# Transposing the probabilities and the heads in 64-row halves, in a fused graph-attention and feed-forward kernel

## The chip, the cores and the metric

The kernel runs on 1 core of one Trainium2 chip. The metric is the device time of one execution in microseconds (us). Its inputs and outputs are float32.

## The reference

`x` has 32 batches of 256 rows and 512 columns, `adj` is a 256 x 256 mask for each batch. Every batch goes through this (H = 8 heads of 64, weights 512 x 512, feed-forward width 2048):

```python
pe = relu(layernorm(x))
edges = layernorm(attn(pe Wq1, pe Wk1, pe Wv1, adj.T) + pe) * g1 + b1
nodes = layernorm(pe + attn(pe Wq2, edges Wk2, edges Wv2, adj)) * g2 + b2
out   = x + layernorm(nodes + gelu(nodes W1 + c1) W2 + c2) * g3 + b3
# attn: softmax(q k^T / 8, masked) v for each head; every projection has a bias
```

## The kernel before, in words

**Arithmetic.** To keep float32 accuracy, nearly every matmul is made of three: each operand is split into a high part (rounded to the fast format, on ScalarE or POOL) and a low part (the rest, mostly on VectorE), and `three` issues hi x hi, hi x lo, lo x hi (L834 to L836).

**Order of the work.** All engines walk the same hand-written schedule (`schedule`): a setup, then 64 halves, then the feed-forward part in 16 passes of 512 rows. A half is one attention (att 1 makes the edges, att 2 the nodes) of one batch. It has two quads of four heads (q = 0 and 1). In a quad TensorE does, in order (`half` under `block.tensor`):

1. `scores` of the four heads (L903). A head has 64 channels, so two heads run side by side in the two 64-row halves of the array, each into its own PSUM bank (`quad_ps`, one bank a head).
2. Projection pieces of a later half (`side_pieces`, place 0), three of them in a regular half.
3. `transpose_probs` for each of the four heads: four transposes of 128 x 128 into the head's bank (L911), each head after its own exponentials. Then `transpose_heads` for two pairs of heads of the quad before: two transposes a pair (L334) into `heads_ps`.
4. Projection pieces again (place 1: two or three of them), the weighting of the values for two heads (`weigh_values`, L928, L929), place 2, and for the other two heads.

In the second half (`is_second`) and the last halves there are fewer pieces, in the very last quads none.

ScalarE in a quad: moves head parts across partitions (`heads_across`, L314), takes the exponentials into `probs` (`exps`, L1041, two rows and two reads of the accumulator a head), splits of place 0 (`side_splits`), copies the transposed probabilities (`probs_hi`, L1049) and so on. VectorE: maxima of the masked scores (L1176), `heads_sum` (L324), splits (L1160), `probs_lo` (L1182) with `head_rows` (L342) after the first two of them, splits, row moments. Each waits on semaphores that count up over the whole run: `s_exp` by a head, `s_probs_t` by a head, `s_heads_t` and `s_rows_ps` by a pair of heads.

**The weights.** Six matrices come as 12 halves of 512 KB. SyncE loads them into six places; `weight_hi` on ScalarE (L1066) and `weight_lo` on VectorE (L1229) split them. Halves 8 to 11 (the e2n_k and e2n_v weights) are first multiplied by the gain of the first norm on VectorE (L1224), in place, after TensorE has multiplied the raw ones by that norm's bias (`bias_product`). In the kernel before, 6 and 7 are split in the quads of the first half, 8 to 11 all in the second quad of the second half: 8 and 9 ahead of `heads_across`/`heads_sum`, 10 and 11 behind them, then `biases` on VectorE. TensorE, ScalarE and the first projection of edges (`project`, side of batch 0) wait for `s_biases` 2. That projection has pieces j = 0 and 1 (transposes), 4, 5 (e2n_k), 6 and 7 (e2n_v); j = 6 waits for weight halves 10 and 11.

**The end.** In the feed-forward part VectorE adds the rows (`sums`, L1661), takes moments (`moments`, `spread`, L1640 to L1648) of the pass before, POOL takes the power (L1495), VectorE normalises (L1653), POOL multiplies by the gain (L1487) and adds to `xr` (L1490), SyncE stores. After the last pass the same steps follow one another with nothing beside them, over four tiles of 128 rows.

Of the kernel before, what the change touches and what calls it, by code (L numbers as in the profile page):

```python
# [62 lines left out]

SETUP_ORDER = [("w", 0), ("w", 1), ("g", 0), ("g", 1), ("w", 2), ("w", 3), ("g", 2), ("w", 4), ("g", 3), ("w", 5),
# [3 lines left out]
WEIGHTS_MID, WEIGHTS_END = (8, 9), (10, 11)  # L68

# [167 lines left out]
class Rows:  # L237
# [3 lines left out]
    def __init__(self, nc, ctx):  # L241
# [47 lines left out]
        self.s_rows_ps = sem("rows_transposed")  # L289
# [117 lines left out]
def attention_part(nc, x, adj, adj_t, w, columns, bv1_row, bv2_row, peeled_rows, node_rows, ff_columns, feed, late):  # L407


    with ExitStack() as ctx:  # L410
# [73 lines left out]
        s_w_scaled = sem("weights_scaled")  # L484
# [26 lines left out]
        s_probs_t = sem("probs_transposed")  # L511
# [317 lines left out]
        def _(pe_eng):  # L829
# [151 lines left out]
            def half(h):  # L981
                for q in range(QUADS):
# [31 lines left out]
        def _(act):  # L1014
# [44 lines left out]
            def weight_hi(n):  # L1059
                name = WEIGHTS[n // 2]  # L1060
                at, loads = w_place(n)
                if n < HALVES - 4:
                    act.wait_ge(s_stage[at], 16 * loads)
                else:
                    act.wait_ge(s_w_scaled, n - (HALVES - 4) + 1)
                act.activation(w_hi[name][:, CH * (n % 2):CH * (n % 2) + CH, :], stage[at], ACT.Copy)\  # L1066
                    .then_inc(s_w_hi, 1)
# [19 lines left out]
            def project(side):  # L1087
                if side.batch == 0:
                    act.wait_ge(s_biases, 2)
                for j in FIRST_EDGES_SPLITS if side.batch == 0 else BETWEEN_SPLITS:  # L1090
                    project_hi(side, j)
                    if side.batch == 0 and j == 5:
# [7 lines left out]
            def half(h):  # L1100
                for q in range(QUADS):
# [15 lines left out]
                    if h.is_second and q == 1:  # L1117
                        for n in WEIGHTS_MID:
                            weight_hi(n)
# [4 lines left out]
                    if h.is_second and q == 1:  # L1124
                        for n in WEIGHTS_END:
                            weight_hi(n)
# [16 lines left out]
        def _(dve):  # L1143
# [72 lines left out]
            def weight_lo(n):  # L1216
                name, (at, loads) = WEIGHTS[n // 2], w_place(n)
                if n >= HALVES - 4:
                    k = n - (HALVES - 4)
                    dve.wait_ge(s_stage[at], 16 * loads)  # L1220
                    dve.wait_ge(s_w_bias, k + 1)
# [4 lines left out]
                    last.then_inc(s_w_scaled, 1)  # L1226
                dve.wait_ge(s_w_hi, n + 1)
                s = (slice(None), slice(CH * (n % 2), CH * (n % 2) + CH), slice(None))
                dve.tensor_tensor(w_lo[name][s], stage[at], w_hi[name][s].bitcast(F32), ALU.subtract)\  # L1229
# [516 lines left out]
```

## Time and profile before

| | |
|---|---|
| median of 3 runs | 3335.25 us (3333.79 to 3335.47) |
| the profiled execution's own time | 3334.47 us |
| its span, first to last instruction | 3332.7 us |
| mean granted TensorE clock | 0.993 of full |
| busy: TensorE matmul | 3270.1 us, 98% |
| busy: weight load / VectorE / ScalarE / POOL | 2917.8 / 2269.2 / 1503.0 / 1492.3 us |
| matmuls (as many weight loads) | 21584 |

How to read it: PE is TensorE's matmuls, PEld its weight loads, which overlap them; DVE is VectorE, ACT ScalarE, SP SyncE. Matmuls are pipelined: one lasts longer than the distance to the next, so costs in a dense stretch are read from start to start. The attention part runs to about 1916 us, the feed-forward part from there on.

### The profile page before, as it was taken

Reading aid. Unit: us, or ns where it says so; the run is one execution under the profiler, and the core shown is the slowest. Engines: PE = TensorE matmul, PEld = TensorE weight load, DVE = VectorE, ACT = ScalarE, POOL = GpSimd, SP = SyncE. Lnnn points to the kernel's source line nnn. Section 1 sums busy time; section 2 is a strip of 40 time slices with the busy share of each in tenths; the row PEclk is TensorE's granted clock in tenths of the full one; section 3 lists DMA queues with packets and bytes.
Section 4 is the critical chain, followed back from the end, with each engine's and each line's share of the span. In section 5 each row is a group of like instructions: output and inputs, shape, how many; then the busy total and the mean of one; then the engine's idle time right before and its main releaser. Section 6 shows DMA issues by size and latency. Waiting matters only on the chain. (4 is left out here: it accounts for less than half of the span.)

```text
span 3332.7 us, 61423 instructions
## 1 busy us (share of the span) xinstructions
PE 3270.1 (98%) x21584; PEld 2917.8 (88%) x21584; DVE 2269.2 (68%) x5749; ACT 1503.0 (45%) x4136; POOL 1492.3 (45%) x1133
## 2 busy tenths in 40 slices
PE   8899999999999999999999899999999999999997
PEld 7799999999999999999999778888888888888886
DVE  6788888888888888888888854444444444444443
ACT  5566666666666666666666631111111111111110
POOL 1355555555555555555555433333333333333334
PEclk9899999999999999999999999999999999999999
DMA  3122322232232332232232251111111111111110
GB/s 125 47 74 71 79 75 74 74 74 74 74 74 71 77 77 74 74 73 75 74 74 72 57 163 51 51 51 50 50 50 50 50 39 37 42 45 44 44 51 26
DMA packets 521789, 217.49 MB, mean 65 GB/s; under 512 B 385472, under 2 KB 465344, under 8 KB 521536
## 3 DMA queue, kind: packets, MB, share of 16 engines
q1 hardware_dynamic: 521536, 214.24, 24.6%
q8 instruction: 144, 2.36, 0.3%
q14 instruction: 109, 0.89, 0.1%
HBM read 148.14 MB, written 66.06 MB: 64 GB/s over the span
## 5 line engine op out<-in xcount | busy, mean ns | idle before, releaser
L834 PE MATMUL proj_ps<-matrices 128*128 128x256 f32 (+1 forms) x2560 | 806.2, 315 | 7.8 <-DVE q_lo L1160 3.4
L836 PE MATMUL proj_ps<-matrices 128*128 128x256 f32 (+1 forms) x2560 | 781.5, 305 | 0.0
L835 PE MATMUL proj_ps<-matrices 128*128 128x256 f32 (+1 forms) x2560 | 781.0, 305 | 0.0
L1596 ACT ACTIVATE hid<-hid_ps,b_c 128x512 f32<-128x512 f32 x256 | 176.6, 690 | 1156.1 <-PE hid_ps L1539 1156.1
L1632 DVE CAST hid_hi<-hid 128x512 fp32r<-128x512 f32 x256 | 157.1, 614 | 712.4 <-ACT hid L1596 712.4
L834 PEld LDWEIGHTS proj_ps<-matrices 128*128 128x128 f32 x2560 | 489.5, 191 | 41.9 <-issue 9.3
L836 PEld LDWEIGHTS proj_ps<-matrices 128*128 128x128 f32 x2560 | 489.6, 191 | 22.1
L1041 ACT ACTIVATE probs<-quad_ps,neg_max 128x256 f32<-128x256 f32 x1024 | 468.7, 484 | 80.1 <-DVE neg_max L1176 71.2
L835 PEld LDWEIGHTS proj_ps<-matrices 128*128 128x128 f32 x2560 | 490.1, 191 | 16.3
L1176 DVE CUSTOM_DVE_ANT_0 quad_ps<-quad_ps,mask 128x256 f32<-128x256 f32 x1024 | 402.0, 458 | 12.7 <-POOL mask L742 8.7
L1537 PE MATMUL hid_ps<-z_t_hi,matrices 128*128 128x512 f32 x1024 | 399.2, 390 | 5.1 <-PEq L410 4.4
L1538 PE MATMUL hid_ps<-z_t_lo,matrices 128*128 128x512 f32 x1024 | 399.1, 390 | 0.0
L1539 PE MATMUL hid_ps<-z_t_hi,matrices 128*128 128x512 f32 x1024 | 398.9, 390 | 0.0
L1554 PE MATMUL out_ps<-matrices,hid_hi 128*128 128x512 f32 x1024 | 398.4, 389 | 0.0
L1555 PE MATMUL out_ps<-matrices,hid_hi 128*128 128x512 f32 x1024 | 398.4, 389 | 0.0
L1556 PE MATMUL out_ps<-matrices,hid_lo 128*128 128x512 f32 x1024 | 398.3, 389 | 0.0
L1495 POOL TENSOR_TENSOR rstd<-var,neg_half 128x4 f32<-128x4 f32 x16 | 16.3, 1018 | 792.2 <-DVE var L1648 792.2
L1182 DVE TENSOR_TENSOR probs_t_lo<-quad_ps,probs_t_hi 128x512 fp32r<-128x512 f32 x512 | 337.7, 680 | 3.2 <-ACT probs_t_hi L1049 3.2
L314 ACT ACTIVATE heads_part<-heads_ps 64x256 f32<-64x256 f32 x512 | 193.7, 378 | 278.5 <-DVE heads_t L324 182.0
L1049 ACT ACTIVATE probs_t_hi<-quad_ps 128x512 fp32r<-128x512 f32 x512 | 268.9, 652 | 2.3
L377 POOL TENSOR_SCALAR rows<-rows,row_mv,row_rstd 128x512 f32<-128x512 f32 x128 | 265.7, 2085 | 6.7
L1634 DVE TENSOR_TENSOR hid_lo<-hid,hid_hi 128x512 fp32r<-128x512 f32 x256 | 253.7, 991 | 8.8
(124 smaller groups left out, 6686.5 us busy)
## 6 DMA issues: line engine op xcount, KB each, us to landing
pe<-x SPq DMA_DIRECT2D x32, 512.0 KB, 3.6
pe_rows<-pe SPq DMA_DIRECT2D x32, 512.0 KB, 2.8
pe_again<-pe_rows SPq DMA_DIRECT2D x32, 512.0 KB, 3.8
node_rows<-rows SPq DMA_DIRECT2D x64, 256.0 KB, 2.9
z_blocks<-node_rows SPq DMA_DIRECT2D x64, 256.0 KB, 4.3
z<-node_rows SPq DMA_DIRECT2D x16, 1024.0 KB, 6.9
xr<-x SPq DMA_DIRECT2D x16, 1024.0 KB, 8.2
out<-xr SPq DMA_DIRECT2D x64, 256.0 KB, 2.0
```

What stands on the lines that cost most here:

```text
L834: mm(out, stat_hi, mov_hi, start=first, stop=False)
L835: mm(out, stat_hi, mov_lo, start=False, stop=False)
L836: return mm(out, stat_lo, mov_hi, start=False, stop=last)
L1041: last = act.activation(probs[:, u % QUAD, t, :], quad_ps[u % QUAD][:, t * N:(t + 1) * N], ACT.Exp, bias=neg_max[:, u % QUAD, t:t + 1], sc ...
L1176: last = dve.tensor_tensor_reduce(s, s, mask[h.slot][:, t, :], -SCALE, 3e38, ALU.add, ALU.min, neg_max[:, u % QUAD, t:t + 1])
L1182: dve.tensor_tensor(probs_t_lo[:, u % QUAD, :, :].rearrange("p t n -> p (t n)"), quad_ps[u % QUAD][:, :], probs_t_hi[:, u % QUAD, :, :].re ...
L1537: mm(o, feed.w1(0, d, f), z_t_hi[:, d, :], start=d == 0, stop=False)
L1538: mm(o, feed.w1(0, d, f), z_t_lo[:, d, :], start=False, stop=False)
L1539: last = mm(o, feed.w1(1, d, f), z_t_hi[:, d, :], start=False, stop=d == DC - 1)
L1554: mm(o, hid_hi[f % 2][:, s], feed.w2(0, f), start=f == 0, stop=False)
L1555: mm(o, hid_hi[f % 2][:, s], feed.w2(1, f), start=False, stop=False)
L1556: last = mm(o, hid_lo[f % 2][:, s], feed.w2(0, f), start=False, stop=f == FT - 1)
```

## The change

1. `transpose_probs` takes a quad and a phase. In phase 0 (`own` = 0) rows 0 to 63 of head 2p go to the bank of head 2p and rows 64 to 127 of head 2p+1 to the bank of head 2p+1; in phase 1 the other two combinations. Every transpose has 64 rows of the stationary operand, 128 columns of it, and a 64 x 64 piece of the identity as the moving one. Phase 0 waits for the exponentials of both heads of a pair, phase 1 for a new semaphore that phase 0 counts up; `s_probs_t` goes up by two heads at the end of a pair's phase 1.
2. The heads of the two pairs before are transposed likewise (`transpose_heads_halves`): the halves of a phase go to the two `heads_ps` banks, phase 0 after both pairs' sums. The feed-forward part keeps `transpose_heads` for the last two pairs.
3. Weight halves 8 to 11 lose their own scaling step: `weight_hi` scales as it copies (two operations), `weight_lo` scales and subtracts (two operations). 8 and 9 are split in quads 0 and 1 of the second half, `biases` follows 9 at once, 10 and 11 are split in the projection behind its splits 0 and 1.
4. The last pass ends tile by tile: sum, moments and variance of one tile at a time; tile 0 is finished by ScalarE and POOL, tiles 1 to 3 by two fused operations each on VectorE; SyncE waits for each tile's own semaphore.

```diff
+    def transpose_heads_halves(self, pe_eng, h, p, own):
+        if own:
+            pe_eng.wait_ge(self.s_first_heads, h.pos * QUADS + p // 2 + 1)
+        else:
+            pe_eng.wait_ge(self.s_heads_t, h.pos * PAIRS + p + 2)
+        for t in range(NT):
+            for a in range(2):
+                b, rows = a ^ own, slice(a * HD, (a + 1) * HD)
+                last = pe_eng.transpose(self.heads_ps[b][:, t * P + a * HD:t * P + (a + 1) * HD],
+                                        self.heads_t[b][rows, t * P:(t + 1) * P], self.ident[rows, rows])
+        if own:
+            last.then_inc(self.s_rows_ps, 2)
+        else:
+            last.then_inc(self.s_first_heads, 1)
...
-            def transpose_probs(h, u):
-                pe_eng.wait_ge(s_exp, h.head0 + u + 1)
-                for j in range(NT):
-                    for t in range(NT):
-                        last = tr(quad_ps[u % QUAD][:, j * N + t * P:j * N + (t + 1) * P],
-                                  probs[:, u % QUAD, t, j * P:(j + 1) * P], ident[:, :])
-                last.then_inc(s_probs_t, 1)
+            def transpose_probs(h, q, own):
+                for p in (2 * q, 2 * q + 1):
+                    if own:
+                        pe_eng.wait_ge(s_first_rows, h.pos * PAIRS + p + 1)
+                    else:
+                        pe_eng.wait_ge(s_exp, h.head0 + 2 * p + 2)
+                    for j in range(NT):
+                        for t in range(NT):
+                            for a in range(2):
+                                u, half_rows = (2 * p + (a ^ own)) % QUAD, slice(a * HD, (a + 1) * HD)
+                                first = j * N + t * P + a * HD
+                                last = tr(quad_ps[u][:, first:first + HD],
+                                          probs[half_rows, u, t, j * P:(j + 1) * P], ident[half_rows, half_rows])
+                    if own:
+                        last.then_inc(s_probs_t, 2)
+                    else:
+                        last.then_inc(s_first_rows, 1)
...
-                    for u in range(q * QUAD, (q + 1) * QUAD):
-                        transpose_probs(h, u)
-                    if q or h.before is not None:
-                        late.transpose_heads(pe_eng, h if q else h.before, (2 * q - 2) % PAIRS)
-                        late.transpose_heads(pe_eng, h if q else h.before, (2 * q - 1) % PAIRS)
+                    for own in range(2):
+                        transpose_probs(h, q, own)
+                        if q or h.before is not None:
+                            late.transpose_heads_halves(pe_eng, h if q else h.before, (2 * q - 2) % PAIRS, own)
...
# weight_hi (ScalarE), halves 8 to 11
+                    for c in range(CH):
+                        d = CH * (n % 2) + c
+                        last = act.activation(w_hi[name][:, d, :], stage[at][:, c, :], ACT.Copy,
+                                              scale=col["norm1_g"][:, d:d + 1])
# weight_lo (VectorE), halves 8 to 11
-                        last = dve.tensor_scalar(stage[at][:, c, :], stage[at][:, c, :],
-                                                 col["norm1_g"][:, d:d + 1], None, ALU.mult)
+                        last = dve.scalar_tensor_tensor(w_lo[name][:, d, :], stage[at][:, c, :], col["norm1_g"][:, d:d + 1],
+                                                        w_hi[name][:, d, :].bitcast(F32), ALU.mult, ALU.subtract)
# half (VectorE; ScalarE likewise with weight_hi)
+                    if h.is_second:
+                        weight_lo(WEIGHTS_IN_QUADS[q])
                     if h.is_second and q == 1:
-                        for n in WEIGHTS_MID:
-                            weight_lo(n)
+                        biases()
...
-                    if h.is_second and q == 1:
-                        for n in WEIGHTS_END:
-                            weight_lo(n)
-                        biases()
# project (VectorE; ScalarE likewise)
                     project_lo(side, j)
+                    if side.batch == 0 and j == 1:
+                        for n in WEIGHTS_END:
+                            weight_lo(n)
...
# last pass, VectorE
+                for t in range(RT):
+                    sum_of(r, par, t)
+                    tile_stats(t)
+                    tile_var(t)
+                    if t == BY_POOL:
+                        for u in range(BY_POOL):
+                            tile_shift(u)
+                for t in range(BY_POOL, RT):
+                    tile_gain(t)
+                for t in range(BY_POOL, RT):
+                    dve.wait_ge(l_gain, t - BY_POOL + 1)
+                    tile_out(t)
# last pass, POOL (BY_POOL = 1)
-                    power(r)
-                    finish(r, par)
+                    tile_power(0)
+                    tile_power(1)
+                    for t in range(BY_POOL):
+                        pool.wait_ge(l_norm, t + 1)
+                        pool.tensor_tensor(z[par][:, t, :], z[par][:, t, :], gain3[:, :], ALU.mult).then_inc(l_scaled, 1)
+                    tile_power(2)
+                    tile_power(3)
+                    for t in range(BY_POOL):
+                        pool.wait_ge(l_scaled, t + 1)
+                        pool.tensor_tensor(xr[par][:, t, :], xr[par][:, t, :], z[par][:, t, :], ALU.add)\
+                            .then_inc(l_final[t], 1)
```

`tile_gain` is one operation (z minus mean, times gain), `tile_out` another (times rstd, plus `xr`), both `scalar_tensor_tensor` over 128 x 512; `tile_shift` makes -mean * rstd for ScalarE's normalising of tile 0.

## Rows read from the trace of the kernel before

**Rows 1.** Busy time by stretch: the repeated turns of the attention part.
```profile
124.00:1845.00 1721.00, 1719.93 (x14326) 1625.42 (x14326) 1462.59 (x4413) 1160.09 (x3516) 948.31 (x742) 1.00 0.30 74
```
**Rows 2.** TensorE's timeline, one group of transposes (start us, length us, what).
```profile
1009.88 1.91 PE L911 MATMUL quad_ps<-ident,probs 128*128 128x128 f32 x16
1011.62 0.60 PE L334 MATMUL heads_ps<-ident,heads_t 128*128 128x128 f32 x4
1011.98 0.48 PE L834 MATMUL proj_ps<-matrices 128*128 128x512 f32 x1
```
**Rows 3.** TensorE's timeline into and out of the scores.
```profile
1003.69 0.28 PE L929 MATMUL heads_ps<-probs_t_lo,matrices 128*128 128x256 f32 x1
1003.89 0.39 PE L903 MATMUL quad_ps<-k_hi,q_hi 64*128 64x256 f32 x2
1004.12 0.28 PE L903 MATMUL quad_ps<-k_lo,q_hi 64*128 64x256 f32 x2
...
1005.31 0.28 PE L903 MATMUL quad_ps<-k_hi,q_lo 64*128 64x256 f32 x2
1005.51 0.39 PE L834 MATMUL proj_ps<-matrices 128*128 128x256 f32 x1
```
**Rows 4.** Weight loads: a group by form; then timelines (two loads at 85.20).
```profile
L911 PEld LDWEIGHTS quad_ps<-ident,probs 128*128 128x128 f32 x2048 | 232.1, 142 | 20.2 <-ACT probs L1041 11.7
...
1003.89 0.19 PEld L903 LDWEIGHTS quad_ps<-k_hi,q_hi 64*128 64x128 f32 x2
1005.51 0.19 PEld L834 LDWEIGHTS proj_ps<-matrices 128*128 128x128 f32 x1
1005.62 0.19 PEld L835 LDWEIGHTS proj_ps<-matrices 128*128 128x128 f32 x1
...
85.20 0.20 PEld L911 LDWEIGHTS quad_ps<-ident,probs 128*128 128x128 f32 x2
```
**Rows 5.** Three more groups' starts on TensorE; the last exponential of all four groups.
```profile
995.40 1.91 PE L911 MATMUL quad_ps<-ident,probs 128*128 128x128 f32 x16
1024.23 1.91 PE L911 MATMUL quad_ps<-ident,probs 128*128 128x128 f32 x16
1038.71 1.91 PE L911 MATMUL quad_ps<-ident,probs 128*128 128x128 f32 x16
...
994.98 0.24 ACT L1041 ACTIVATION_READ_ACCUMULATOR probs<-quad_ps,neg_max 128x1 f32 x1
1010.08 0.24 ACT L1041 ACTIVATION_READ_ACCUMULATOR probs<-quad_ps,neg_max 128x1 f32 x1
1024.94 0.24 ACT L1041 ACTIVATION_READ_ACCUMULATOR probs<-quad_ps,neg_max 128x1 f32 x1
1039.22 0.24 ACT L1041 ACTIVATION_READ_ACCUMULATOR probs<-quad_ps,neg_max 128x1 f32 x1
```
**Rows 6.** VectorE's timeline between the groups of 995.40 and 1009.88.
```profile
1003.92 0.88 DVE L1160 SCALAR_TENSOR_TENSOR q_lo<-proj_ps,n2e_q_b_col,q_hi 128x256 fp32r<-128x256 f32 x2 [0.45 <-ACT q_hi L1030]
```
**Rows 7.** TensorE's timeline, the last group of transposes.
```profile
1906.02 3.85 PE L911 MATMUL quad_ps<-ident,probs 128*128 128x128 f32 x16 [3.71 <-ACT probs L1041]
```
**Rows 8.** Timelines around the late weights.
```profile
106.73 1.11 PE L855 MATMUL proj_ps<-ident,rows 128*128 128x128 f32 x4 [11.99 <-DVE bias_parts L1263]
...
109.41 0.55 PE L834 MATMUL proj_ps<-matrices 128*128 128x256 f32 x1 [0.71 <-ACT matrices L1020]
...
92.67 1.06 ACT L1066 ACTIVATE matrices<-w_extra 128x1024 fp32r<-128x1024 f32 x1 [2.85 <-DVE w_extra L1224]
...
93.76 1.23 DVE L1229 TENSOR_TENSOR matrices<-w_extra,matrices 128x1024 fp32r<-128x1024 f32 x1 [1.13 <-ACT matrices L1066]
```
**Rows 9.** Timelines after the last matmul.
```profile
3312.42 2.73 DVE L1661 TENSOR_TENSOR z<-out_ps,z 128x512 f32<-128x512 f32 x4 [1.52 <-PE out_ps L1556]
3319.25 3.81 DVE L1653 TENSOR_SCALAR z<-z,mv,rstd 128x512 f32<-128x512 f32 x4 [1.20 <-POOL rstd L1495]
...
3325.36 4.91 POOL L1490 TENSOR_TENSOR xr<-xr,z 128x512 f32<-128x512 f32 x4
```

More of the change, by code:

```diff
@@ L68 @@
 WEIGHTS_MID, WEIGHTS_END = (8, 9), (10, 11)
+WEIGHTS_IN_QUADS = {0: 8, 1: 9}
 W_PLACES = 6
@@ L1061, in weight_hi @@
                 at, loads = w_place(n)
+                act.wait_ge(s_stage[at], 16 * loads)
                 if n < HALVES - 4:
[L1063 removed]
+                    last = act.activation(w_hi[name][:, CH * (n % 2):CH * (n % 2) + CH, :], stage[at], ACT.Copy)
                 else:
[L1065 to L1067 removed]
+                    for c in range(CH):
+                        d = CH * (n % 2) + c
+                        last = act.activation(w_hi[name][:, d, :], stage[at][:, c, :], ACT.Copy,
+                                              scale=col["norm1_g"][:, d:d + 1])
+                last.then_inc(s_w_hi, 1)
             def setup():
@@ L1216, in weight_lo @@
             def weight_lo(n):
[L1217 to L1221, printed above, removed]
+                name, at = WEIGHTS[n // 2], w_place(n)[0]
+                dve.wait_ge(s_w_hi, n + 1)
+                if n < HALVES - 4:
+                    s = (slice(None), slice(CH * (n % 2), CH * (n % 2) + CH), slice(None))
+                    last = dve.tensor_tensor(w_lo[name][s], stage[at], w_hi[name][s].bitcast(F32), ALU.subtract)
+                else:
                     for c in range(CH):
                         d = CH * (n % 2) + c
-                        last = dve.tensor_scalar(stage[at][:, c, :], stage[at][:, c, :],
-                                                 col["norm1_g"][:, d:d + 1], None, ALU.mult)
[L1226 to L1229, printed above, removed]
-                    .then_inc(s_w_lo, 1)
+                        last = dve.scalar_tensor_tensor(w_lo[name][:, d, :], stage[at][:, c, :], col["norm1_g"][:, d:d + 1],
+                                                        w_hi[name][:, d, :].bitcast(F32), ALU.mult, ALU.subtract)
+                last.then_inc(s_w_lo, 1)
             def setup():
@@ L1273, in project @@
                     project_lo(side, j)
+                    if side.batch == 0 and j == 1:
+                        for n in WEIGHTS_END:
+                            weight_lo(n)
                     if side.batch == B - 1:
@@ L1398, in feed_forward_part @@
         f_stored = [sem(f"out_stored{i}") for i in range(2)]
+        BY_POOL = 1
+        l_stats, l_mv, l_var = sem("last_stats_ready"), sem("last_means_ready"), sem("last_var_ready")
+        l_rstd, l_shift = sem("last_rstd_ready"), sem("last_shift_ready")
+        l_norm, l_gain = sem("last_rows_normalised"), sem("last_rows_gain")
+        l_scaled = sem("last_rows_scaled")
+        l_final = [sem(f"last_rows_done{t}") for t in range(RT)]
         def schedule(do_setup, do_pass, loop):
@@ L1463, in do_pass @@
                 for t in range(RT):
-                    sp.wait_ge(f_final, r * RT + t + 1)
+                    if last:
+                        sp.wait_ge(l_final[t], 1)
+                    else:
+                        sp.wait_ge(f_final, r * RT + t + 1)
                     hold(sp, f_passed["sp"])
@@ L1601, in do_pass @@
                         late.z_raw(act, r + 1, f - (FT - DC - 1))
+                if last:
+                    for t in range(BY_POOL):
+                        act.wait_ge(l_shift, t + 1)
+                        act.activation(z[par][:, t, :], z[par][:, t, :], ACT.Identity, bias=shift[:, t:t + 1],
+                                       scale=rstd[:, t:t + 1]).then_inc(l_norm, 1)
             schedule(setup, do_pass, act.Fori)
@@ L1684, in do_pass @@
                         rows_split(r + 1, c)
-                sums(r, par)
                 if last:
-                    moments(r, par)
-                    spread(r)
-                    normalise(r, par)
+                    finish(r, par)
+                else:
+                    sums(r, par)
             schedule(setup, do_pass, dve.Fori)
```

48 lines of the change are left out of this document (35 added, 13 removed).

## The prediction

> **What bounds the kernel now.** I read first the table of stretches: from 124 to 1845 us, the 30 or so repeated turns of the attention part, TensorE is busy 1719.9 of 1721 us at full granted clock, VectorE 1462.6 us (85%), ScalarE 67% [rows 1]. So what TensorE is spared there comes off the end, up to the point where VectorE's or ScalarE's chains arrive late. Next I read TensorE's timeline around one group of transposes: 16 for four heads, 4 for the pairs before, from 1009.88 to about 1012.06, 2.18 us or 0.109 us each [rows 2]. Four such groups make a turn of 57.67 us (995.40 in one, 1024.23 and 1038.71 in the other half, rows 5), and 1721 / 57.67 = 29.8 turns. Then the timeline of the scores, the only work that already runs in 64-row halves [rows 3], the weight loads [rows 4], and the end of the exponentials [rows 5].
>
> **The transposes: what a pair will cost.** A full transpose is a load of 128 columns and a matmul of 128; now two half ones, of 64 rows each and into different banks, carry 64 moving columns each. In the scores two 64-row matmuls of 256 columns start together every 0.12 us (12 pairs from 1003.89 to 1005.51, less the two switches) [rows 3], and their two loads stand as one row of 0.19 us, as long as one alone [rows 4]: halves run side by side. Which of load and matmul sets today's 0.109 us? The load of a transpose lasts 0.142 us against 0.19 for an ordinary one, and where the queue had stood idle the second of two follows 0.06 us after the first (two loads in 0.20 us at 85.20), while ordinary ones follow after 0.11 (1005.51, 1005.62) [rows 4]. So the load takes 0.06, the matmul sets 0.109, and at half the columns it takes 0.055. No row shows a 64-row transpose; the bounds are 0.055 (matmul alone) and 0.12 us (two loads in turn). I take 0.06, the load, since the load rows are of this very operation.
>
> Around it comes a **change of mode**. Into the scores the gap is 0.20 instead of 0.12 and the next one 0.23: +0.08 and +0.11 (a load nobody hides); out of them the same, 1005.31 to 1005.51 and on [rows 3]. For a transpose the hidden load is 0.06. That is 0.15 us in and 0.20 out, paid by each group. The Trainium skill, "TensorEngine Tiling (Array Packing)", Key Properties, says that a change of tiling mode drains the engine; here the drain is the 0.08 to 0.09 us, already in the sum.
>
> **The wait that is added.** The first halves of the second pair of heads now wait for the exponentials of all four heads, after only 4 pairs of transposes (0.39 us after the old start, with the switch). Before, the fourth head came after 12 transposes (1.3 us). The last exponential ends, against the first transpose: 995.22 against 995.40 (-0.18), 1010.32 against 1009.88 (+0.44), 1025.18 against 1024.23 (+0.95), 1039.46 against 1038.71 (+0.75) [rows 2, 5]. From then 16 pairs are left, 0.96 us, and 0.20 to get out. With E that end, a group costs 0.39 + 0.96 + 0.20 = 1.55 us if E is early, and else E + 0.05 (a wait's latency, my estimate) + 0.06 + 0.96 + 0.20 = E + 1.27:
> - E = -0.18: 1.55 against 2.18, so 0.63 saved.
> - The group after it: TensorE comes 0.63 early, VectorE can't quite follow. It had 0.45 us of waiting left there (for ScalarE's q_hi, itself paced by TensorE) [rows 6]; but the transposed probabilities of the group before reach it some 0.2 later, as both halves must be through. E grows by 0.63 - 0.25 = 0.4 to 0.84: 2.11, 0.07 saved.
> - E = 0.95: this E hangs on TensorE's own weighting of values (heads, turned blocks, maxima follow it), so it stays: 2.22, 0.04 lost.
> - E = 0.75: 2.02, 0.16 saved.
> Together 0.82 us a turn, 24 us over 29.8 turns. The second halves wait for the first ones of the same pair, 6 pairs or 0.36 us back; a transpose lasts 1.91 - 15 x 0.109 = 0.27 us now [rows 2], some 0.22 with half the columns, and a wait 0.05, so this should just hide. The later hand-over to ScalarE (about 0.3 us) is covered in a turn by the projections before the weighting of values.
>
> That cover is missing in the first groups and in the last five, where the exponentials are late already (the last group starts with a wait of 3.71 us and spans 3.85 us) [rows 7]. There a late group ends 0.3 us later than now, and in about three the weighting waits 0.7 us more. I take 4 us lost. Transposes: **-20 us**.
>
> **The late weights.** TensorE stands idle 12.0 us before the first projection of edges (106.73), whose own matmuls begin at 109.41 [rows 8]. What it waits for is four weight halves on VectorE and ScalarE in turn: scale, copy (1.06 us on ScalarE), subtract (1.23 us on VectorE, waiting 1.13 for the copy) [rows 8], then five small ones. After the change the scaling rides on the other two; half 8 goes ahead into the first quad of the second half, 9 stays before the biases, 10 and 11 go behind the first splits of the projection, where nothing needs them for two projections (some 5.7 us). No row shows the fused forms: I take 1.2 us for each half on either engine, nearest to today's single operations; the ends are 1.06 (no dearer than ScalarE's one copy) and 2.1 (each of its two operations as long as that copy). Half 8 stands ahead of the maxima that the next transposes wait for: 1.2 lost. Half 9 and the biases leave TensorE some 1.1 us idle. 12.0 - 1.2 - 1.1 = 9.7: **-10 us** (-7 to -12). SyncE's loads keep their order; halves 10 and 11 free their places long before those are loaded again.
>
> **The last rows.** Now, from the sum of the first tile at 3312.42: sums, four moments, one power, normalising by 3323.06, then eight POOL operations to 3330.27, 2.4 us before the end [rows 9]. New: VectorE takes each tile through sum, moments, mean and variance, about 1.75 us (0.68 for the sum, by rows 9 as 2.73 / 4, nearly as much for the moments, the rest small ones with their waits; my estimate), so until 3319.6; then three tiles of gain and three of output with no POOL in them. No row shows them; an operation of this size takes 0.68 beside nothing (the sums) and 0.95 beside POOL (3.81 / 4) [rows 9]. POOL is busy only during the gains, so 0.85 and 0.65: 4.5 us, to 3324.1, and 2.4 to the end: 3326.5 against 3332.7, **-6 us** (-4 to -8). POOL's one tile (two operations of 1.2, from 4.91 / 4, after ScalarE's norm) is through before.
>
> **Sum.** 20 + 10 + 6 = 36 off the profiled execution's 3334.47 gives 3298.5; the median is 0.8 above that execution, so 3299 us.
>
> **Rivals.**
> A. *A pair costs 0.11 us, not 0.06.* Either the load is as long as an ordinary one or the two halves' loads take turns. For it: loads, not matmuls, would then pace the transposes, and only loads double in number. Against it: the 0.06 at 85.20. It decides from about 0.075 us a pair on. Price: early groups 0.64 + 1.76 + 0.20 = 2.60 (+0.42), the late one E + 0.16 + 1.96 = 3.07 (+0.89); 3 x 0.42 + 0.89 = 2.15 a turn, +64 over 29.8; about +12 in the first and last groups; with the -16 of the other two parts +60: 3395 us, slower. The Trainium skill, "TensorE: Matmul & The Clock Gate", LDWEIGHTS, speaks for this: a load's time goes with its columns whatever its rows, 128 at 1.2 GHz or 107 ns. Of rows the trace agrees (64-row loads 0.19 too), of the time for a transpose's load it does not.
> B. *The second halves' wait does not hide.* If each of its three waits shows 0.12 us (a load behind a wait isn't drawn ahead), 0.35 x 119 groups = +42: about 3341, no change or just slower. For it: 0.36 us of distance against some 0.27 leaves little.
> C. *The exponentials do not hold it up*, as VectorE follows TensorE and finds slack: 4 x 0.63 x 29.8 = 75, so 3334.5 - 75 + 4 - 16 = 3248. Against it: E is set by a chain of in-order work, and it is already over 0.39 in three groups of four.
> D. *The weights' stall moves instead of going*: if the fused operations are slow or the clock falls there, the part is worth 3, not 10: 3306, inside my range.
>
> **Chances.** Forecast with D 0.65, A 0.17, B 0.12, C 0.06. The forecast's own range, from the bounds (0.055 to 0.068 a pair: -35 to -5 for the transposes; weights and tail as given), is 3275 to 3318. To leave out no more than two in ten I go up to B: 3266 to 3340, leaving out A and C. A measurement of this kernel can tell 0.2% (6.7 us) from no change. Faster: the forecast, C and a little of B, 0.78; same: 0.05, from B; slower: A and the rest of B, 0.17.
>
> **What would show it.** Right: half transposes starting in twos every 0.06 us; groups of 1.5 to 2.2 us where they were 2.18; new waits of TensorE for the probabilities of 0.5 us in three of four groups; the 12.0 us gone down to about 1; the last sum to the end about 14 us. Wrong: twos 0.11 apart (A), a gap before each second-half block (B), groups of 1.55 throughout (C), or a projection that waits for the probabilities' low parts in the repeated turns.

## The result, and the profile after

The changed kernel takes 3309.86 us in the median of four runs (3302.87 to 3316.26), the kernel before in the same comparison 3335.36 us (3333.79 to 3338.58). The ratio is 0.9921, 95% interval 0.9909 to 0.9932: 25.5 us faster, beyond the 0.2% that this kernel's measurement tells apart. Forecast were 3299 us and a range of 3266 to 3340. The profiled execution is the fastest of the four, 3302.87 us, 31.6 below that of the kernel before. The four runs spread over 13 us, where those of the kernel before spread over 5; the experiments show why.

TensorE's timeline of one repeated turn, its four groups of transposes (start us, length us, what; in brackets what the engine waited for):

```profile
917.52 0.28 PE L855 MATMUL proj_ps<-matrices 128*128 128x256 f32 x1
917.73 0.72 PE L940 MATMUL quad_ps<-ident,probs 64*128 64x64 f32 x16
918.29 0.29 PE L350 MATMUL heads_ps<-ident,heads_t 64*128 64x64 f32 x4
918.41 0.67 PE L940 MATMUL quad_ps<-ident,probs 64*128 64x64 f32 x16
918.92 0.29 PE L350 MATMUL heads_ps<-ident,heads_t 64*128 64x64 f32 x4
919.14 0.39 PE L853 MATMUL proj_ps<-matrices 128*128 128x256 f32 x1
...
932.28 0.46 PE L940 MATMUL quad_ps<-ident,probs 64*128 64x64 f32 x8 [0.19 <-ACT probs L1072]
...
945.77 0.46 PE L940 MATMUL quad_ps<-ident,probs 64*128 64x64 f32 x8
946.69 0.46 PE L940 MATMUL quad_ps<-ident,probs 64*128 64x64 f32 x8 [0.46 <-ACT probs L1072]
...
961.16 0.46 PE L940 MATMUL quad_ps<-ident,probs 64*128 64x64 f32 x8 [0.37 <-ACT probs L1072]
```

Read the first group: the second halves, 8 pairs, take from 918.41 to 918.92, 0.51 us or 0.064 a pair, the first halves of the heads, 2 pairs, 0.12 us, and the whole group 1.41 us (917.73 to 919.14) where [rows 2] has 2.10. In the other three a block of eight ends, and the next waits for the exponentials. The switch into the mode costs 0.09 us (0.21 from the matmul before, instead of 0.12). The four groups take 1.39, 1.80, 2.07 and 1.81 us (medians over the turns, from the first half transpose to the next work), 2.10 each before.

The waits of TensorE and of VectorE (us in all, times, longest), then two lines of the view of one tile, that of the stored edges (the issues' length in ns, smallest, median, largest; the landings):

```profile
PE quad_ps L940 <- ACT probs L1072: 48.5, 98, 4.6
PE proj_ps L853 <- DVE matrices L1184: 4.1, 4, 1.1
...
DVE turned L1247 <- DMA blocks<-edge_rows: 7.2, 9, 1.2
DVE turned L1247 <- DMA blocks<-pe_rows: 1.1, 4, 0.4
```

```profile
L617 SPq DMA_DIRECT2D blocks<-edge_rows x120: 557/673/2482, 138.2 to 1794.6; - x120
...
DMA to landing us min/median/max: 2.6/3.0/4.7
```

The first line is the forecast new wait; some 30 us of it are in the regular turns (0.19 + 0.46 + 0.37, 29.5 times). The 7.2 us of the third line were not forecast: in nine turns VectorE waits for the finished edges to come back from memory. In the kernel before it never waited for them, though their landings varied as much there; the same line of its view:

```profile
DMA to landing us min/median/max: 2.6/2.9/4.5
```

One late turn, the worst, on SyncE's queue, VectorE and TensorE:

```profile
1044.70 1.22 SPq L625 DMA_DIRECT2D edge_rows<-rows  x2
1048.35 2.76 SPq L617 DMA_DIRECT2D blocks<-edge_rows  x4
...
1101.46 1.21 SPq L625 DMA_DIRECT2D edge_rows<-rows  x2
1106.90 2.77 SPq L617 DMA_DIRECT2D blocks<-edge_rows  x4
```

```profile
1112.06 0.71 DVE L1247 STREAM_TRANSPOSE turned<-blocks 128x512 f32<-128x512 f32 x1 [1.22 <-DMA blocks<-edge_rows]
```

```profile
1118.26 0.46 PE L940 MATMUL quad_ps<-ident,probs 64*128 64x64 f32 x8 [1.36 <-ACT probs L1072]
...
1120.25 0.41 PE L854 MATMUL proj_ps<-matrices 128*128 128x256 f32 x1
...
1122.50 0.28 PE L854 MATMUL proj_ps<-matrices 128*128 128x256 f32 x1
```

From the store to the loads it takes 3.65 us in an ordinary turn (1044.70 to 1048.35) and 5.44 here. So VectorE turns the blocks 1.22 us late, its maxima stand behind that, and TensorE's next group waits 1.36 us, where 0.46 is usual. After this stop the same matmuls take 0.41 instead of 0.28 us for some 3 us: the granted clock of 1115 to 1120 is 0.87 and of 1120 to 1125 0.79, in the ten us on one side and the five on the other 1.00. From this group to the next it takes 16.89 us (1116.44 to 1133.33), from the same group one turn earlier to its next 14.56 (1059.39 to 1073.95): 2.3 us more. Two parts make it up. Two other late turns have the same wait of 1.36 us (groups at 1345.59 and 1517.52) and keep a granted clock of 1.00; they take 15.46 us. So 0.9 us is the late transfer, and the other 1.4 the lower clock, which in the repeated turns of this trace appears only here. The longer distances in all the late turns together make about 8 us.

The late weights and the last rows. TensorE ahead of the first projection of edges; one fused half on ScalarE and on VectorE; then, in a fence of their own, the rows after the last matmuls:

```profile
98.47 1.03 PE L874 MATMUL proj_ps<-ident,rows 128*128 128x128 f32 x8
100.63 0.36 PE L853 MATMUL proj_ps<-matrices 128*128 128x256 f32 x1 [1.13 <-DVE matrices L1184]
...
78.29 1.33 ACT L1100 ACTIVATE matrices<-w_extra,norm_g_col 128x512 fp32r<-128x512 f32 x2
82.52 1.41 DVE L1259 SCALAR_TENSOR_TENSOR matrices<-w_extra,norm_g_col,matrices 128x512 fp32r<-128x512 f32 x2
```

```profile
3286.51 0.69 DVE L1718 TENSOR_TENSOR z<-out_ps,z 128x512 f32<-128x512 f32 x1 [1.52 <-PE out_ps L1610]
3288.27 0.69 DVE L1718 TENSOR_TENSOR z<-out_ps,z 128x512 f32<-128x512 f32 x1
...
3293.56 3.07 DVE L1745 SCALAR_TENSOR_TENSOR z<-z,mv,gain 128x512 f32<-128x512 f32 x3
...
3296.56 2.07 DVE L1750 SCALAR_TENSOR_TENSOR xr<-z,rstd,xr 128x512 f32<-128x512 f32 x3
```

The wait of 11.99 us in [rows 8] is gone; 1.13 stand at the projection itself, where 0.71 stood before. From the first tile's sum to the end (3301.1) it is 14.6 us; before it was 20.3.

The time between the profiled executions thus divides: up to the first regular turn -9.6 us; then 29.5 turns, -18.9; then the last groups, lasting 2.7 us longer (so -25.8 in all at the start of the last group); the rows at the end -5.7.

### The profile page after: what moved, and what is told of

Its sections match the earlier page's. It is cut to its first block and busy times, and to the rows that moved or that the text cites. A ratio compares the mean times of both kernels' runs of the same rounds, so it can differ in the third digit from the quotient of the medians.

```text
span 3301.1 us, 66534 instructions
## 1 busy us (share of the span) xinstructions
PE 3214.6 (97%) x24140; PEld 2821.5 (85%) x24140; DVE 2266.7 (69%) x5751; ACT 1507.4 (46%) x4141; POOL 1486.1 (45%) x1130
```

## The experiments

The theory: the exponentials' end (E, counted from a group's first transpose) sets what a group costs, and VectorE's list sets E; with less slack in that list, the transfer of the edges, store and load, is on the path in some turns. Rivals: the transposes gave less because of their own cost or of the clock; the shares of the three parts are other than the trace seems to say.

**Each part by itself, and the edges early.** Three kernels take one part of the change each (the diff ahead of the prediction, cut to that part). The fourth is the changed kernel without its wait for the stored edges: it loads other rows of the same size in their place, so it leaves out that the second attention works on the edges just made. Its edit:

```
-                    sp.wait_ge(s_edge_stored, side.batch * 16 * NT)
-                    src = edge_rows[:, :]
+                    src = peeled_rows[side.batch * N:(side.batch + 1) * N, :]
```

> The kernel before with the transposes in halves alone (late weights and last rows as before). Theory (each part by itself, with what the changed kernel's trace shows): a regular turn 57.67 -> about 56.75 us, 29.5 turns = -27; some 8 us given back in sporadic turns in which VectorE's turning of edge blocks waits for the transfer of the stored edges; some 3 to 4 lost in the first and last groups: -16 +- 4, so about 3319, ratio 0.995. TensorE still stands about 12 us idle ahead of the first projection of edges, and the time from the last sum of the first tile to the end is still about 20 us. Rival 1 (the transposes gained what I forecast and more, -20 to -24, and the other two parts gave less than the trace seems to say): 3311 to 3315. Rival 2 (the transposes gave nearly nothing over the whole, most came from weights and rows): above 3326.

> The kernel before with the late weights of the change alone (halves 8 to 11 at their new places, scaling fused into ScalarE's copy and VectorE's subtraction; transposes and last rows as before). Theory: TensorE's 12.0 us of idle time ahead of the first projection go down to some 1 to 2, half 8 ahead of VectorE's maxima costs 1 to 2 of it: -10 +- 1.5, about 3325, ratio 0.997. Rival (the stall moves to another projection, since halves 10 and 11 come late): -3 or less, 3332 or more, with a new wait of TensorE behind the second projection.

> The kernel before with the last rows of the change alone. Theory: the first tile's sum to the end takes 14.6 us where it takes 20.3: -5.7 +- 0.5, about 3329.5, ratio 0.9983. Rival (in the changed kernel part of this was the end of the attention part being earlier): -3 or less.

> The changed kernel, except that the loading of edge blocks doesn't wait for the stored edges of its own batch: it reads the rows of the peeled edges that lie in memory from the start, so the attention beyond the first edges works on other edges than the reference's. Instructions, sizes and numbers of transfers are the same. Theory (in some turns the chain store, landing, load, landing is late, VectorE's turning of the blocks waits 0.3 to 1.2 us for it, and the next group's exponentials are late by as much): the waits of the turning for the loaded rows (7.2 us in 9) go to about 0, all turns take 56.75 us, and the whole comes out 6 to 10 us below the changed kernel: about 3300, ratio to the kernel before 0.9895 to 0.990, with runs that differ by 3 us rather than by 13. Rival 1 (the sporadic late turns come from something else, such as the granted clock or TensorE's own queue): no change against the changed kernel, 3308 +- 4, and its spread stays. Rival 2 (the gain stops at the next limit): waits of the turning gone, but the turns where they were just as late for another reason, -3 or less.

Measured (kernel before: 3334.89 us):

| | median us (range) | ratio (95%) | against before |
|---|---|---|---|
| transposes alone | 3327.26 (3324.89 to 3330.74) | 0.9977 (0.9968 to 0.9986) | -7.6 |
| late weights alone | 3322.63 (3321.94 to 3323.44) | 0.9963 (0.9949 to 0.9976) | -12.3 |
| last rows alone | 3330.18 (3328.71 to 3333.31) | 0.9986 (0.9977 to 0.9995) | -4.7 |
| changed, edges early | 3295.18 (3294.01 to 3295.53) | 0.9879 (0.9864 to 0.9894) | -39.7 |

The three add up to 24.6 of the change's 25.5; with runs that spread over 6 us in one kernel and 13 in the other, so close a sum is partly luck. Up to the first regular turn the weights alone give -12.4 us in the profiles and the transposes alone +1.5, together -9.6, so 1.3 us are lost between them there. The last rows alone gained 4.7 where 5.7 were expected, though their stretch shortened as forecast (20.3 to 14.6 us): in that profile the stretch starts 2.0 us later than before, and why stays open.

The transposes by themselves fell short of my expectation (-16) and landed where the second rival stood (above 3326: they gave little, most came from weights and rows). As a statement of the shares this rival holds: 7.6 us against 12.3 + 4.7. What it leaves open is why, and the trace shows that: the wait for the edges is larger there:

```profile
PE quad_ps L939 <- ACT probs L1071: 51.8, 100, 4.5
...
DVE turned L1243 <- DMA blocks<-edge_rows: 12.9, 16, 1.5
```

Over the 29.5 turns this kernel gains 14.4 us; at 56.73 us a turn, the median with early edges, it would have gained about 27, so some 13 went back. With early edges the wait is gone, the runs agree within 1.5 us, and the time is 14.7 us below the changed kernel (by the ratios to the kernel before, 0.9921 and 0.9879, 14.0), more than the 6 to 10 that I expected from the profiled execution, the fastest of its four. Both rivals of that run are out: the lower clock in the worst turn came with its late transfer, and in this trace the granted clock is 1.00 through all the turns.

**Four edits that tell E's part from the transfers' part.** The turnings moved (in the changed kernel and, the same, in the kernel before; POOL's splitting of the turned blocks moves with them, behind the mask of the next half):

```
-                    if q == QUADS - 1 and h.att == 2 and h.turn is not None:
-                        turn_blocks(h.turn)
+                    if q == 0 and h.att == 1 and h.side is not None and not h.side.by_pe:
+                        turn_blocks(h.side)
```

The stores by tile (`s_ln0` counts the first tile's normalising):

```
-                sp.wait_ge(s_ln, half.pos + 1)
                 for t in range(NT):
+                    sp.wait_ge(s_ln if t else late.s_ln0, half.pos + 1)
                     sp.dma_start(edge_rows[t * P:(t + 1) * P, :]
```

The order, from two rounds (own = 0, 1) over both pairs to one pair after the other:

```
+                    for p in (2 * q, 2 * q + 1):
+                        for own in range(2):
+                            transpose_probs(h, p, own)
+                            if heads and not own:
+                                late.transpose_heads_halves(..., p % 2)
```

> The changed kernel, with VectorE's two turnings of edge blocks (1.46 us) moved from the end of the second halves' lists to behind the eight maxima of the half that follows, and POOL's splitting of them behind that half's mask. Theory (the last of the four exponentials, E, sets the length of a group, and VectorE's list sets E): in the group behind it E falls from +0.87 to about -0.6 us after TensorE's arrival, so it costs 1.4 instead of 2.07 us: 0.6 to 0.7 us a turn, -18 to -20 in 29 turns. And the loading of the blocks gets 3.4 us more time, so the late turns vanish as they did with early edges: another -10 to -14. Together about 3278, ratio 0.983. Rival 1 (E of the next groups grows by what this one gives, as the chain of VectorE is simply full): the DMA's part alone, 3295. Rival 2 (TensorE's projection of the edges' k now waits for POOL's splits, which end about when it starts): a new wait of 0.5 us or more in each turn at that projection, 3290 to 3300.

> The kernel before with the same move of the turnings alone (no transposes in halves). Theory: whole transposes reach the fourth head 1.3 us after the start, so E = +0.95 costs nothing there, no transfer is late, and taking 1.46 us off E gives nothing: within 2 us of the kernel before, 3333 to 3337, ratio 1.000. Rival (VectorE's order sets the turn in the kernel before as well): -10 or more.

> The changed kernel, with each of the two tiles of finished edges stored as soon as POOL has normalised it, instead of both after the second. Only one issue (0.6 us) then lies between the end of normalising and the loading of blocks, so the blocks land some 0.6 us earlier. Theory (the late turns come from the chain normalise, store, load, land): 0.6 us off each late wait of 0.3 to 1.2 us, so more than half of the 7 to 13 us: -5 to -8 against the changed kernel, 3302 to 3305. Rival (the lateness is in the landing of the stores or loads, several us at a time): -2 or less.

> The changed kernel, with the half transposes in another order: first pair of heads (first halves), the earlier pair's heads (first halves), first pair (second halves), and only then the second pair of heads, heads, second pair. TensorE then has 10 to 12 pairs ahead of the wait for the last exponential and 10 behind it, instead of 4 and 16. But each wait of second halves for first ones then has 2 pairs (0.12 us) in between instead of 6, so two waits of 0.15 to 0.2 us show in each group. Theory (both distances count: E gates the group, and the second halves' wait needs about 0.3 us): groups with late E -0.1 to -0.2 us, the one with early E +0.3 to +0.4, sum of a turn within 0.3 us of 0: within 10 us of the changed kernel. Rival 1 (the second halves' wait costs nothing at any distance): three groups shorter by 0.36, -30 us. Rival 2 (a wait costs much more than 0.3 us at this distance): slower by over 15 us.

Measured (kernel before: 3335.16 us):

| | median us (range) | ratio (95%) |
|---|---|---|
| changed, late turnings | 3280.55 (3279.14 to 3282.46) | 0.9837 (0.9823 to 0.9850) |
| before, late turnings | 3335.63 (3333.30 to 3340.18) | 1.0001 (0.9992 to 1.0010) |
| changed, stores by tile | 3295.56 (3294.50 to 3295.82) | 0.9880 (0.9864 to 0.9895) |
| changed, other order | 3297.66 (3297.24 to 3301.07) | 0.9890 (0.9875 to 0.9905) |

Stores by tile keep all arithmetic and the real dependence on the edges, and bring what the early edges brought: not -5 to -8 but -14.3. I had taken 0.6 us off each wait. The traces show 0.9: from the start of normalising to the loads it takes 6.97 us in the median where it took 7.89. The slowest of the 30 turns, 7.89 against 9.68, waited for nothing. The store now starts before the second tile is normalised, and the loads follow 4.46 to 5.70 us behind its start, 4.78 in the median:

```profile
1041.54 2.59 SPq L627 DMA_DIRECT2D edge_rows<-rows  x2
1046.33 2.85 SPq L619 DMA_DIRECT2D blocks<-edge_rows  x4
...
1098.30 2.59 SPq L627 DMA_DIRECT2D edge_rows<-rows  x2
1103.07 2.85 SPq L619 DMA_DIRECT2D blocks<-edge_rows  x4
```

The same 1.46 us of VectorE's work moved out of the way is worth nothing in the kernel before (E 0.96 to -0.18 in that group, the turn 57.67 us both times) and 29 us in the changed one: 14 as with the early edges, and 0.48 us in each turn (56.75 to 56.27). The third group:

```profile
935.73 0.71 PE L940 MATMUL quad_ps<-ident,probs 64*128 64x64 f32 x16
936.27 0.29 PE L350 MATMUL heads_ps<-ident,heads_t 64*128 64x64 f32 x4
936.40 0.66 PE L940 MATMUL quad_ps<-ident,probs 64*128 64x64 f32 x16
936.89 0.29 PE L350 MATMUL heads_ps<-ident,heads_t 64*128 64x64 f32 x4
937.11 0.38 PE L853 MATMUL proj_ps<-matrices 128*128 128x256 f32 x1
...
939.77 0.36 PE L853 MATMUL proj_ps<-matrices 128*128 128x256 f32 x1 [0.24 <-POOL matrices L809]
```

The third group takes 1.39 where it took 2.07, and the fourth 1.56 where it took 1.81. Of these 0.93 us the turn keeps 0.48: at the projection that now waits for POOL the next matmul starts 0.52 us behind the one before (939.25 to 939.77), where 0.12 is usual, so 0.40 goes back there. The second rival of that run is there, below the 0.5 that it asked for, and the turns gave 14 us and not 18 to 20.

In the other order the second halves start some 0.3 us after the start of the last first halves that they wait for, though only 2 pairs (0.12 us) lie between. So the wait needs about 5 pairs (0.3 / 0.063), and the 6 of the change hide it: rival B of the prediction is out. Its regular turn is 56.71, within 0.05 of the changed kernel's. The median is 12.2 us below the changed kernel's, where I expected at most 10 either way, and I can't assign it: the two profiled executions differ by 5.1 us, of which the regular turn makes 1; how many turns are late may differ between runs, which no trace shows, and this kernel still waits for the edges 10 times (6.9 us).

**The slope of E, and an order that spares the wait.** Two kernels with the heads' halves between the two pairs (second without late turnings), two with x us more in VectorE's list ahead of every four heads' maxima:

```
+                        transpose_probs(h, 2 * q, own)
+                        if heads:
+                            late.transpose_heads_halves(..., own)
+                        transpose_probs(h, 2 * q + 1, own)
```

```
+                    for _ in range(3):
+                        at_least(dve, s_pause, len(pauses))
+                        dve.memset(pause[:, :], 0.0).then_inc(s_pause, 1)
+                        pauses.append(1)
                     for u in range(q * QUAD, (q + 1) * QUAD):
                         maxima(h, u)
```

> The version with the late turnings, with each group's half transposes reordered: first pair (first halves), the earlier pair's heads (first halves), second pair (first halves), then the same for the second halves. Two pairs more (0.12 us) lie ahead of the wait for the last exponential and two fewer behind it; second halves still come 6 pairs behind their first ones. Theory (a group with a late E costs E plus what is left behind the wait): -0.12 us in the two groups of a turn whose E is late (E = 0.62 and 0.36), nothing in the two others: -0.24 x 29.5 = -7, so about 3273.5, ratio 0.9816. Rival (E moves with TensorE: what is left out of a group comes back as a later E of the next): under 3 us. A gain above 10 us would fall out of both.

> The changed kernel with stores by tile, and with the reordered groups of the run before (turnings at their old place). Three of four groups have a late E (0.61, 0.88, 0.62). Theory: -0.12 us in each of the three, -0.36 x 29.5 = -10.6 against stores by tile alone (3295.6): about 3285, ratio 0.985. Rival (E follows TensorE and takes it back): under 4 us, 3292 or more.

> The kernel before with three small memsets of VectorE, one after the other, ahead of the four heads' maxima of every group: VectorE's list grows by x, some 0.3 to 0.5 us, and each E with it. Theory (whole transposes reach the fourth head 1.3 us after their start, so E is free up to 1.25 or so): E becomes about x - 0.18, 0.44 + x, 0.95 + x, 0.75 + x; with x = 0.4 only the third passes 1.25, by 0.1: about +3 to +5 us in all, ratio 1.001 to 1.002. Rival (VectorE's list sets the turn already in the kernel before): +1.2 us or more a turn, +35.

> The changed kernel with stores by tile (no late transfers), with the same three memsets ahead of every four heads' maxima. Theory (in three groups of four a later E is paid one for one): +3x a turn, with x = 0.4 +1.2 us, +35 over 29.5 turns: about 3331, ratio 0.9985; per group E + 1.20 to 1.27 stays. Rival 1 (VectorE has slack, the waits of TensorE come from ScalarE alone): under 10 us. Rival 2 (VectorE's list is full everywhere, and the first group's E is late as well): +4x, +47.

Measured (kernel before: 3336.26 us):

| | median us (range) | ratio (95%) |
|---|---|---|
| late turnings, heads between | 3273.14 (3272.53 to 3274.11) | 0.9812 (0.9799 to 0.9826) |
| stores by tile, heads between | 3287.90 (3287.66 to 3288.34) | 0.9857 (0.9841 to 0.9872) |
| before, with pauses | 3354.58 (3354.22 to 3355.24) | 1.0057 (1.0042 to 1.0072) |
| stores by tile, with pauses | 3343.36 (3341.74 to 3345.62) | 1.0021 (1.0011 to 1.0031) |

E and the cost of the four groups of a turn, medians over the turns, from the starts and ends in the traces:

| | E | cost | turn |
|---|---|---|---|
| before | -0.18, 0.44, 0.96, 0.75 | 2.10, 2.10, 2.10, 2.10 | 57.67 |
| before, pauses | 0.03, 0.94, 1.42, 1.49 | 2.10, 2.10, 2.32, 2.40 | 58.16 |
| changed, by tile | -0.25, 0.61, 0.88, 0.62 | 1.40, 1.81, 2.08, 1.81 | 56.75 |
| the same, pauses | -0.04, 1.11, 1.34, 1.12 | 1.40, 2.31, 2.54, 2.32 | 58.22 |
| late turnings, heads between | -0.25, 0.61, -0.25, 0.36 | 1.40, 1.69, 1.40, 1.43 | 56.03 |

With whole transposes a group costs 2.10 us or E + 0.90, whichever is more, so E is free up to 1.20 us. With halves it costs 1.40 or E + 1.20, so E is free up to 0.2 and then paid one for one: 1.47 us a turn for a pause of some 0.48. In all that run lost 47.8 us, where I expected 35. That is the figure of its second rival (the first group late as well), but the table rules this rival out: the first group's E stays early, -0.04, and its cost 1.40; the pause was longer than the 0.4 that I had put in. The same pause costs 0.49 a turn in the kernel before. There my 3 to 5 us missed the measured 18: x was 0.5, and the fourth E grew by 0.74; the turns make 14 of the 18, and the rest is not assigned. TensorE's timeline with pauses, the third group, has the wait doubled:

```profile
967.66 0.46 PE L943 MATMUL quad_ps<-ident,probs 64*128 64x64 f32 x8
969.06 0.46 PE L943 MATMUL quad_ps<-ident,probs 64*128 64x64 f32 x8 [0.93 <-ACT probs L1075]
```

The order with the heads between took 7.4 us off (7 expected) with the late turnings, and 7.7 (10.6 expected) without them: there the fourth E rose from 0.62 to 0.71, and in two turns of its trace VectorE waits for the edges again (0.26 and 1.05 us; the slowest way from normalising to loads is 9.2 us). So the 0.9 us that the stores by tile gave covers most of the transfers' spread, not all of it. The version with the late turnings is the fastest kernel of the study, 63 us below the kernel before.

## Why the prediction was right or wrong

**The pair.** 0.06 us forecast, 0.064 measured (8 pairs in 0.51 us). In the records a load of a half lasts 0.141 us on the mean, as long as one of a whole. The Trainium skill, "TensorE: Matmul & The Clock Gate", LDWEIGHTS, would have each load of 128 columns take 107 ns: two loads within 0.06 us do not agree with that rule, and rival A with its 3395 us is out.

**The switch and the wait.** 0.15 in; measured 0.09 at the entry. An early group was to cost 1.55 and costs 1.39 + 0.09; a late one E + 1.27 and costs E + 1.20 + 0.09, with E counted from the later start. The wait's latency, an estimate of 0.05 without a row behind it, is 0.05 from the end of the last exponential to the next transpose (median of the late groups). The Trainium skill, "TensorEngine Tiling (Array Packing)", Key Properties, has a change of mode drain the engine; the 0.09 us agree with a drain, and a short one.

**E in a turn.** Forecast -0.18, 0.84, 0.95, 0.75; measured -0.26, 0.60, 0.87, 0.61. Forecast saving 0.82 us a turn, measured 0.91. That these are so close is partly luck. The prediction took 2.18 us for today's group, to the end of its last transpose; from start to start [rows 2] has 2.10 (1009.88 to 1011.98). With 2.10 its own costs save 0.50 a turn. The early group's new cost was as much too high (1.55 against 1.48), and the second group's E, 0.84 forecast, came to 0.60. C (no hold-up) and B (3 x 0.12 a group) are out.

**What failed: all turns taken as alike.** The sum took the saving of one turn times 29.8, and put the transfers of the edges at nothing, without a reason: -24. The regular turns did give 0.91 x 29.5 = 26.8, but 7.9 went back in the profiled execution, and some 8 to 21 in the four runs (against the 3295 of the version without late turns). The transposes alone gave 7.6 us where I had 20 (24 less 4); with early edges they are worth about 23 (39.7 less the 12.3 and 4.7 of the other parts). The missed step is a chain that the change does not touch: normalise on POOL, store, landing, load, landing, turning on VectorE. Its landings vary by 2 us; before, all of that was covered, and a later E was free up to 1.2 us as well. The change used up both covers. In the prediction's terms it is a rival that I did not write down.

**The range.** The median of 3310 lies inside the stated range, and even inside the narrower 3275 to 3318 (by its own terms 3280 to 3319). For the transposes that is luck: their -7.6 us lies near the end of "-35 to -5", but that end was made from a dearer pair, which did not come.

**First and last groups.** 4 us lost forecast; in the kernel with the transposes alone 1.5 us at the start and 3.3 at the end.

**The late weights.** -10 forecast, -12.3 measured alone. The fused half takes 1.33 us on ScalarE and 1.41 on VectorE, where I took 1.2; still, the first regular turn starts 12.4 us earlier in the kernel with this part alone. The costs that I gave came about as forecast: the weighting of values starts 1.2 us later (92.28 to 93.48), and 1.13 + 0.28 us of waiting stand in the projections, where 0.71 stood. The gain beyond them is the clock, which my sum had at nothing. In the kernel before, TensorE's stop of 12 us was followed by a granted clock of 0.50 from 100 to 110 us, the lower of its two levels, and of 0.73 from 110 to 115. With this part alone it is 1.00 from 95 us on. The stretch of the stop, then a matmul of the first projection before and with this part alone:

```profile
94.80:106.80 12.00, 0.07 (x1) 0.07 (x2) 8.33 (x17) 3.92 (x5) 0.00 (x0) 0.67 0.00 1
...
110.19 0.41 PE L834 MATMUL proj_ps<-matrices 128*128 128x256 f32 x1
...
98.39 0.28 PE L853 MATMUL proj_ps<-matrices 128*128 128x256 f32 x1
```

From this projection's start to the next scores it takes 15.51 us before (106.73 to 122.24) and 14.05 here (95.79 to 109.84), with 0.70 us more of waiting in it: so the clock gives about 2.2 us. D is out: behind the first projection TensorE waits 0.27 us, at 106.89 in the changed kernel, and no more.

**The last rows.** -6 forecast, -5.7 in the profile, -4.7 measured alone. Tile by tile VectorE takes 1.76 us (1.75 forecast, though four of them end at 3319.4 and not 3319.6), the gains 1.02 each (0.85) and the outputs 0.69 (0.65).

So the whole came out 11 us above the forecast: weights 2 better, rows 1 worse, transposes 12 worse.

## What to carry to other kernels

A saving on the bounding engine is also taken from every cover that this engine's time gave. List what is hidden by less than the saving and varies by more than its slack, transfers through memory first, and look at the slowest of its repetitions, not the median. When runs begin to spread, look for a wait that occurs in some turns only: moving 1.46 us of VectorE's work, or storing a tile as soon as it is done, was worth more here than the transposes had been. An edit that is worth nothing can become worth 29 us once the bound has moved, so edits are tried again. And a stop of the bounding engine can cost more than its length: look at the granted clock behind it, and count what comes back.

## What the runs showed of the hardware

- Two half transposes of 64 rows in fp32 start every 0.064 us, where a whole one takes 0.109; the pair costs 0.59 of the whole.
- The stores of the edges (256 KB for each tile) and the loads of their blocks (128 KB each), both issued by SyncE, land 2.6 us after their issue at least, 3 in the median, and 4.5 to 4.8 at most, in the kernels before, changed and with the transposes alone. The Trainium skill, "DMA: Bandwidth & Descriptors", Anatomy of one DMA, puts the fixed part of transfers that GpSimd issues at about 2 us, most of it the confirmation of the write. The smallest landing here, 2.6 us on SyncE's queue, does not contradict that; the tail to 4.8 us is these traces'.
- In the repeated turns TensorE stood idle for 1.36 us in 11 groups, three in the trace of the changed kernel and eight in that of the transposes alone. Behind two of them the granted clock fell (0.79 over 1120 to 1125 us in the one, 0.66 over 220 to 225 in the other), and matmuls of 256 columns started 0.21 us apart where 0.12 is usual; behind the other nine it stayed 1.00. What tells the two from the nine is not shown.
- A stop of 12 us, in the kernel before, was followed by a granted clock of 0.50 and then 0.73 in full work; it cost about 2.2 us on top of its length.
- A wait of one block of TensorE on the end of another needs about 0.3 us from the last start; six pairs of 0.06 us hide it.
